# Softmax maxima transposed by halves of the queries in a two-row transformer stack, with both rows unrolled and x loaded one row ahead

## The diff under test

- The maxima of a group are split, turned, copied and placed in two halves, by queries (c = 0 and c = 1). The first half is complete after the first `FIRST_C` blocks of pass 1. Pass 2 waits for the first half at its first step and for the second half at its fifth.
- In later groups the turns come six places after the half's last block instead of three.
- In group 0, the first half is turned inside the front (after block 20), the second half at place 4 of pass 2. The six early blocks of group 1 leave the front and are dealt among the first six places of group 0's pass 2, where group 1's blocks are shifted to follow them.
- mT, now twice as large, lies on a part of xn.
- The loop over the rows is written out. The first row's x is loaded in the prologue; the second row's, tile by tile, after the store of the tile that lay there. The barriers and the clearing of semaphores between the rows are gone.

```diff
-        mT = sb("mT", [P, 2, P], BF16)
+        mT = xn[:, 0:1, :].rearrange("p a n -> p (a n)").bitcast(BF16).rearrange("p (g c n) -> p g c n", g=2, c=CHUNKS)
...
                     lo.sp(sp)
+                    sp.dma_start(x[:], tokens(0)).then_inc(x_first, 16)
...
+        def tokens(row):
+            return io["x"][row].rearrange("(t p) n -> p t n", p=P)
...
             def sp(sp):
-                if kind == "load":
-                    xi = io["x"][bass.ds(row, 1), :, :].rearrange("o (t p) n -> p (o t) n", p=P)
-                    for t in range(TILES):
-                        sp.dma_start(x[:, t, :], xi[:, t, :]).then_inc(x_in[t], 16)
                 if norms == 0:
-                    xo = out[bass.ds(row, 1), :, :].rearrange("o (t p) n -> p (o t) n", p=P)
+                    xo = out[row].rearrange("(t p) n -> p t n", p=P)
                     for t in range(TILES):
                         sp.wait_ge(x_new, t + 1)
                         sp.dma_start(xo[:, t, :], x[:, t, :]).then_inc(stored, 16)
+                        if row + 1 < BATCH:
+                            sp.wait_ge(stored, 16 * (t + 1))
+                            sp.dma_start(x[:, t, :], tokens(row + 1)[:, t, :]).then_inc(x_next, 16)
                     sp.wait_ge(stored, 16 * TILES)
+                    if row + 1 < BATCH:
+                        sp.wait_ge(x_next, 16 * TILES)
...
-            AHEAD, TURN_LAG = 0.17, 3
+            AHEAD, TURN_LAG = 0.17, 6
...
-            last = max(i for i in range(4 * len(PASS2)) if (1, len(PASS1) - 1) in DEAL[i // 4][i % 4])
-            TURN_MAX = last + TURN_LAG
+            FIRST_C = len([b for b in PASS1 if b[0] == 0 and b[5] < 4])
+            at = lambda b: next(i for i in range(4 * len(PASS2)) if (1, b) in DEAL[i // 4][i % 4])
+            TURN_FIRST = 4
+            TURN = [min(at(b) + TURN_LAG, 4 * len(PASS2) - 1) for b in (FIRST_C - 1, len(PASS1) - 1)]
+            FIRST_DEAL, nth = [[[] for _ in range(4)] for _ in PASS2], 0
+            for i in range(4 * len(PASS2)):
+                here = DEAL[i // 4][i % 4]
+                for _ in range(sum(1 for ahead, b in here if ahead == 1) + (1 if i < EARLY else 0)):
+                    FIRST_DEAL[i // 4][i % 4].append((1, nth))
+                    nth += 1
+                FIRST_DEAL[i // 4][i % 4] += [(ahead, b) for ahead, b in here if ahead == 2]
...
             for b in range(len(PASS1)):
                 FRONT.append(("max", b))
                 if b % 2 == 1 and rest:
                     FRONT.append(rest.pop(0))
+                if b == 20:
+                    FRONT.append(("turn", 0))
-            START = len(PASS1) + EARLY
+            START = len(PASS1)
...
-                def place(g):
-                    sp.wait_ge(mT_ready, g + 1)
+                def place(g, c):
+                    sp.wait_ge(mT_ready, CHUNKS * g + c + 1)
                     for side in range(sides):
-                        of = 96 // sides
-                        sp.dma_start(aug_q[m_row + side * rows:m_row + side * rows + 3, g % SLOTS],
-                                     mT[of * side:of * side + of, g % 2, :]).then_inc(placed[g % 2], 16)
+                        of = 3 * per_c // sides
+                        sp.dma_start(aug_q[m_row + side * rows:m_row + side * rows + 3, g % SLOTS, c],
+                                     mT[of * side:of * side + of, g % 2, c, :]).then_inc(placed[c][g % 2], 16)
...
-                    if k == 0 and pair == 0:
-                        pe.wait_ge(placed[g % 2], 16 * sides * (g // 2 + 1))
+                    if j == 0 and pair == 0:
+                        pe.wait_ge(placed[c][g % 2], 16 * sides * (g // 2 + 1))
...
-                turn_max(0)
-                for b in range(EARLY):
-                    pass1(1, b)
                 pe.wait_ge(p1_free, START)
                 pe.wait_ge(mT_ready, 1)
...
-                            for ahead, b in DEAL[k][place]:
+                            for ahead, b in pl.deal(g)[k][place]:
                                 if g + ahead < groups:
                                     pass1(g + ahead, b)
-                            if 4 * k + place == TURN_MAX and g + 1 < groups:
-                                turn_max(g + 1)
+                            if g == 0 and 4 * k + place == TURN_FIRST:
+                                turn_max(0, 1)
+                            if 4 * k + place in TURN and g + 1 < groups:
+                                turn_max(g + 1, TURN.index(4 * k + place))
...
-                def minus_max(g):
+                def minus_max(g, c):
                     dve.wait_ge(p1_free, n1[0])
                     m = mx[:, g % 2]
-                    settle(dve.tensor_tensor(m[:, 0, 4:, :], m[:, 0, 4:, :], m[:, 1, 4:, :], ALU.max))
+                    if c:
+                        settle(dve.tensor_tensor(m[:, 0, 4:, :], m[:, 0, 4:, :], m[:, 1, 4:, :], ALU.max))
...
-                dve.wait_ge(v_kept, TILES)
-                dve.memset(ps[:, ACC, :], 0.0).then_inc(clean, 1)
-                minus_max(0)
-                keep_max(0)
-                for b in range(EARLY):
-                    maxima(1, b)
+                    elif what == "turn":
+                        dve.wait_ge(v_kept, TILES)
+                        dve.memset(ps[:, ACC, :], 0.0).then_inc(clean, 1)
+                        keep_max(0, 0)
                     elif what == "max":
                         maxima(0, n)
+                        if n == pl.FIRST_C - 1:
+                            minus_max(0, 0)
+                minus_max(0, 1)
...
-        with nc.Fori(0, BATCH) as row:
+        for row in range(BATCH):
...
-            nc.all_engine_barrier()
-            engines = [nc.sync, nc.scalar, nc.vector, nc.gpsimd, nc.tensor]
-            for i, s in enumerate(old):
-                engines[i % len(engines)].sem_clear(s)
-            old.clear()
-            nc.all_engine_barrier()
+        nc.all_engine_barrier()
+        engines = [nc.sync, nc.scalar, nc.vector, nc.gpsimd, nc.tensor]
+        for i, s in enumerate(old):
+            engines[i % len(engines)].sem_clear(s)
+        old.clear()
+        nc.all_engine_barrier()
```

More of the change, by code:

```diff
@@ L256, in prologue @@
             with Phase(nc, old) as ph:
-                ld_small, ld_idx, ld_fc, idx_clear, id_ready = [ph.sem(n) for n in ("ld_small", "ld_idx", "ld_fc", "idx_clear", "id_ready")]
+                ld_small, x_first, ld_idx, ld_fc, idx_clear, id_ready = [ph.sem(n) for n in ("ld_small", "x_first", "ld_idx", "ld_fc", "idx_clear", "id_ready")]
                 lut_parts, diag_ready, hit_ready, decoding, kept_hi, kept_lo, lo_stored = [
@@ L322, in _ @@
                     sp.wait_ge(ld_small, 16 * len(small))
+                    sp.wait_ge(x_first, 16)
                 @block.gpsimd
@@ L503, in _, with row_tiles @@
                         turn_weights(1, j)
-        def row_tiles(ph, name, kind, w=None, bias=(), norms=1, split=None, before=None, row=None, hidden=None):
+        def tokens(row):
+            return io["x"][row].rearrange("(t p) n -> p t n", p=P)
+        def row_tiles(ph, name, kind, w=None, bias=(), norms=1, split=None, before=None, row=0, hidden=None):
             LATE = 2 if norms == 2 else 3
             sem = lambda s: ph.sem(f"{name}_{s}")
-            x_in = [sem(f"x_in{t}") for t in range(TILES)] if kind == "load" else None
             turned_in, attnT_ready, po_ready, x_new = sem("turned_in"), sem("attnT_ready"), sem("po_ready"), sem("x_new")
@@ L519, in row_tiles @@
             var_ready, sd_ready, n_ready = ([sem(f"{s}{j}") for j in range(2)] for s in ("var_ready", "sd_ready", "n_ready"))
+            x_next = sem("x_next") if norms == 0 else None
             lag = 2 + norms
@@ L597, in pe @@
                         late(pe)
-                    if kind != "load" and t < TILES:
+                    if kind != "there" and t < TILES:
                         project(t)
@@ L614, in residual @@
                 def residual(t):
-                    if kind == "load":
-                        dve.wait_ge(x_in[t], 16)
+                    if kind == "there":
                         return
@@ L982, in plan @@
                 DEAL[at // 4][at % 4].append((ahead, b))
-            last = max(i for i in range(4 * len(PASS2)) if (1, len(PASS1) - 1) in DEAL[i // 4][i % 4])
-            TURN_MAX = last + TURN_LAG
+            FIRST_C = len([b for b in PASS1 if b[0] == 0 and b[5] < 4])
+            at = lambda b: next(i for i in range(4 * len(PASS2)) if (1, b) in DEAL[i // 4][i % 4])
+            TURN_FIRST = 4
+            TURN = [min(at(b) + TURN_LAG, 4 * len(PASS2) - 1) for b in (FIRST_C - 1, len(PASS1) - 1)]
+            assert EARLY < FIRST_C and TURN_FIRST < TURN[0] < TURN[1]
+            FIRST_DEAL, nth = [[[] for _ in range(4)] for _ in PASS2], 0
[5 more added lines that the diff above has]
+                FIRST_DEAL[i // 4][i % 4] += [(ahead, b) for ahead, b in here if ahead == 2]
```

(82 more changed lines are left out.)

## What the kernel has to compute

```python
# 16, 32 and 16 heads of 16, 8 and 16 features
scores = jnp.einsum('bhqd,bhkd->bhqk', Q, K) / jnp.sqrt(d)
scores = jnp.where(causal, scores, -jnp.inf)       # the second one adds c[q] - c[k] of forget gates
attn = jax.nn.softmax(scores, axis=-1)
out = jnp.einsum('bhqk,bhkd->bhqd', attn, V)
```

## The kernel as it stood

| | before |
|---|---|
| time, median of 3 runs | 2015.16 us (2013.95 to 2021.14) |
| the profiled execution's own time | 2016.65 us |
| its span | 2015.0 us |
| PE busy | 1738.0 us (86%) |
| DVE busy | 1368.7 us (68%) |
| ACT busy | 1053.4 us (52%) |
| POOL busy | 243.9 us (12%) |

### Its profile

The page is one execution under the profiler, slowest core; times in us unless marked ns, Lnnn a source line. Parts: engine busy times, 40 slices in busy tenths (PEclk is TensorE's granted clock), DMA queues, the critical chain, the costliest instruction groups (busy, mean ns, idle before and its releaser), DMA issues. The chain is left out here.

```text
span 2015.0 us, 33167 instructions
## 1 busy us (share of the span) xinstructions
PE 1738.0 (86%) x12188; PEld 956.3 (47%) x12196; DVE 1368.7 (68%) x2953; ACT 1053.4 (52%) x1845; POOL 243.9 (12%) x389
## 2 busy tenths in 40 slices
PE   7778989989998998977767898988999899898777
PEld 5633337534443753436453343753444376343646
DVE  6658835388884648838755883538888464883876
ACT  6443664436667433655444366443666743365544
POOL 0020220000000001125142022000000000123514
PEclk9987999979999997998887899997999999799888
DMA  7046010311100136000103600031110013600010
GB/s 230 29 120 92 2 38 9 100 50 35 35 3 4 43 103 89 2 1 1 32 23 109 103 2 24 22 97 53 35 32 5 2 45 92 100 2 1 1 31 22
DMA packets 60669, 91.59 MB, mean 45 GB/s; under 512 B 12724, under 2 KB 46564, under 8 KB 59748
## 3 DMA queue, kind: packets, MB, share of 16 engines
q1 hardware_dynamic: 60504, 89.42, 18.5%
HBM read 65.04 MB, written 23.56 MB: 44 GB/s over the span
## 5 line engine op out<-in xcount | busy, mean ns | idle before, releaser
L1559 DVE TENSOR_REDUCE mx<-ps 128x1 f32<-128x512 f32 (+4 forms) x1248 | 731.8, 645 | 140.3 <-PE ps L1329 114.7
L1537 ACT ACTIVATE probs<-ps 128x1024 f32<-128x1024 f32 (+3 forms) x640 | 492.1, 824 | 358.8 <-PE ps L1354 259.1
L1323 PE MATMUL ps<-arena_k,arena_q 61*128 61x512 bf16 (+7 forms) x1536 | 423.4, 351 | 22.9 <-DVE mx L1559 15.0
L1354 PE MATMUL ps<-arena_q,arena_k 99*128 99x512 bf16 (+7 forms) x1536 | 342.8, 332 | 17.7 <-DMA arena_q<-mT 7.4
L1387 PE MATMUL ps<-probs,v_aug 128*9 128x512 f32 (+7 forms) x2560 | 272.3, 498 | 13.0 <-ACT u_sb L1525 11.5
L1323 PEld LDWEIGHTS ps<-arena_k,arena_q 96*128 96x128 bf16 (+1 forms) x1536 | 128.8, 100 | 321.1 <-DVE mx L1559 230.0
L1329 PE MATMUL ps<-masks 64*128 64x128 bf16 (+5 forms) x1120 | 193.4, 243 | 0.0
L1354 PEld LDWEIGHTS ps<-arena_q,arena_k 99*128 99x128 bf16 (+1 forms) x1536 | 116.8, 97 | 124.2 <-ACT probs L1537 43.8
L680 ACT ACTIVATE sd<-var 128x1 f32<-128x1 f32 x144 | 29.2, 203 | 227.7 <-DVE var L633 227.7
L1329 PEld LDWEIGHTS ps<-masks 64*128 64x128 bf16 (+1 forms) x1120 | 102.7, 104 | 36.6 <-issue 7.9
L1600 DVE RECIPROCAL rec<-ps 128x16 f32<-128x16 f32 x64 | 16.1, 251 | 152.4 <-PE ps L1396 152.4
(11 more groups left out here) (189 smaller groups left out, 2964.0 us busy)
## 6 DMA issues: line engine op xcount, KB each, us to landing
parts_scratch<-arena_q SPq DMA_DIRECT2D x30, 384.0 KB, 3.9
arena_q<-parts_scratch SPq DMA_DIRECT2D x72, 128.0 KB, 8.0
wL_lo<-wlo_scratch SPq DMA_DIRECT2D x4, 2144.0 KB, 7.8
parts_scratch<-attn_tok SPq DMA_DIRECT2D x12, 384.0 KB, 2.7
arena_k<-parts_scratch SPq DMA_DIRECT2D x12, 384.0 KB, 7.2
wA<-in_wA SPq DMA_DIRECT2D x3, 1024.0 KB, 7.5
arena_q<-parts_scratch SPq DMA_DIRECT2D x48, 64.0 KB, 2.7
arena_k<-parts_scratch SPq DMA_DIRECT2D x12, 256.0 KB, 8.9
```

The costliest lines, as they stand in the source:

```text
L1323: mm = pe.matmul(bank[:, h, :], aug_q[r0:r0 + rows1, s, t // 4, slot + h, t % 4 * P:(t % 4 + 1) * P], aug_k[r0:r0 + rows1, s, half, slot + ...
L1354: return pe.matmul(ps[:, bank + a, 0:N], aug_k[r0:r0 + rows2, s, j // 4, slot, j % 4 * P:(j % 4 + 1) * P], aug_q[r0:r0 + rows2, s, c, slot ...
L1537: act.activation(prob(i)[:, :, 0:N], ps[:, b:b + 2, 0:N], ACT.Exp, scale=scale).then_inc(exp_done, 1)
L1559: dve.tensor_reduce(mx[:, g % 2, half, t, h0:h0 + per], ps[:, bank, 0:per * n].rearrange("p (h n) -> p h n", h=per), AX, ALU.max).then_inc ...
```

## Forecast, written ahead of the run

The prediction took TensorE as the busy engine (86% of the span), idle where maxima are turned. Gains of 12 + 20 + 5 + 2 = 39 us, cut to 34 for new waits, gave 2015.2 - 34 = 1981 us, range 1966 to 1999.

## Measured

The kernel now needs 2.4% more time.

| | before | after |
|---|---|---|
| time, median (4 runs each) | 2018.15 us | 2064.57 us |
| ratio, 95% interval | | 1.0241 [1.0223, 1.0259] |
| span of the profiled execution | 2015.0 us | 2062.6 us |
| PE / DVE / ACT busy | 1738.0 / 1368.7 / 1053.4 us | 1767.3 / 1401.4 / 1058.7 us |

The change made the kernel slower by 2.4%. mT lies on xn, so a placing reads "arena_q<-xn".

A forecast was written before the change was run, and what follows sets the result against it.

The forecast's parts named there:

- new waits at the second turn: TensorE waiting at the added turn of a group's second half; should eat some of the 39 us, leaving 34 us.
- Fronts: Start of each of the six attention segments, up to pass 2: 2 us net gain each, 12 us in all.
- Pass 2 sooner: At each front, pass 2 can start after group 0's last maximum, about 6 us earlier.
- What comes back inside group 0: The six early blocks moved from the front into group 0's pass 2: about 2.5 us of TensorE at full clock.
- Later turns: 26 turns outside the fronts: about 27 us idle hidden, some 7 us back for second transpose and VectorE steps: 20 us.
- The strongest way to the other side: Twice as many VectorE splits stall pass 1's banks in all 32 groups by 2 us: 2040 us; slower given 0.04.
- Rows: Between the rows, 5 us of VectorE's 9.95 us idle for x; first row's load hidden in the prologue, 2 us.
- the alternation of store and load in one queue: Between the rows, store and load alternate tile by tile, so only 5 us of VectorE's 9.95 us idle was counted.

## Review

### Why the prediction was wrong

**The main cause of the slowdown: a small transfer that TensorE needs at once was put behind loads for later groups in the one DMA queue.** The second half of group 0's maxima is wanted at the fifth step of pass 2, but its placing stands in SyncE's program after the loads of groups 2 and 3. TensorE waited 40.4 us for it in six places (2.4 to 13.8 us each). With that one line moved ahead of the loads, and nothing else, the kernel took 2025.37 us instead of 2064.57. With the placings of group 1 also ahead of the last load, its ratio to the kernel before fell to 0.9974 [0.9957, 0.9991] from the change's 1.0241: 2.7%, or some 54 us, hung on the order in that queue.

The delay had two forms. In the second attention the queue's issue was late: 56 small transfers took from 418.94 to 446.1 us to issue, 0.49 us each, while the DMA engines were busy only 0.18 to 0.23 of the time, and the placing let TensorE go on 2.8 us after its issue began. The Trainium skill, page "DMA: Bandwidth & Descriptors", section "Issuing engines are not separate DMA queues", says that the time on the sequencer to start a DMA "is usually small relative to the DMA itself". In this stretch it set the pace, as one issue followed another at 0.49 us each and left the DMA engines idle for four fifths of the time; the measured figure decides here. In the first attention the issue was prompt (178.35, with the maxima copied at 178.3), but the transfer landed only in time for TensorE to go on at 186.52, when the loads issued before 169.4 had drained; the DMA engines' busy share was full (1.04 and 1.05) until the wait began at 183.67. The same page, section "Queues, rings and completion order", says that each engine consumes its descriptors in ring order; this wait agrees with that, though no run here split it from plain sharing of the engines.

Point by point:

- **The sum had no term for the queue.** It went through TensorE and VectorE, took it that the later turn and the placing by halves would hide what the turns had cost, and allowed 5 us in all for new waits at the second turn. That was the step that failed: the second half's placings alone cost 40.4 us of waiting. The forecast was 34 us faster (1981 us); the change was 46 us slower (2064.57 us against 2018.15).
- **Fronts: 2 us net each, 12 us in all, was forecast; 6 us came.** Pass 2 sooner, the first half of the step, held: with the placings of groups 0 and 1 moved ahead of the loads, the six fronts fell by 29 us, 4.9 each (191.9 to 162.7), where 6 less 2 for the split ahead of the last maximum were counted. What comes back inside group 0 was too small: 2.5 us a segment were counted for the six blocks, and in that kernel the first chunks (group 0's first half in pass 2) grew by 3.9 each, 81.9 to 105.3 us in all: 2.6 in the second attention and 4.6 in the other two. No run separates why. Fronts and first chunks together went from 273.8 to 268.0 us. The first scores of pass 2 still waited 15.8 us in six places for VectorE's last maxima.
- **Later turns: 20 us was forecast, and they cost 8 us** (the chunks of pass 2 behind group 0 went from 688.9 to 697.3 us in the changed kernel). The idle time of TensorE was real, but uneven, and it was counted as free once removed. In the kernel before, TensorE waited 2.6 us for split and placing at the last turn of the second attention, about 1 us at its usual turns, and 0.2 us at a usual turn of the first. In the second attention VectorE was busy 89% of the steady state, and the second split there moved the wait from the turn to pass 1: 3.3 + 0.9 us of waits in four groups went, and 6.2 us came. Only at the last turn of each segment did the step gain: the chunk that holds it, with VectorE busy 66% of the time in the second attention, became 1.5 us shorter there. The six such chunks fell by 8.2 us, and all the others behind group 0 rose by 16.6. With group 0's second placing ahead of the loads, one split and an earlier turn for each later group again made the kernel 5.8 us faster (2019.53 us against 2025.37). The strongest way to the other side that the prediction named, splits that stall pass 1, was thus there, but at about 0.8 us a split in that stretch (6.2 us over eight splits), where it had counted 2 us a group, and not as the main cause.
- **Rows: 7 us was forecast, and 5.8 us measured** with the rows written out alone (2009.41 us; ratio 0.9963 [0.9948, 0.9978]). This step held, the alternation of store and load in one queue included: it leaves 4.48 of the 9.95 us between the rows.

With the placings of groups 0 and 1 ahead of the loads that they do not need, the whole change (0.9974 of the time before) is no faster than its row part alone (0.9963). So the halves of the maxima gained nothing that these runs can tell from zero.

What stays open is how the loss of the halves in later groups splits between the second split and the later turn, which were undone together, and what halves for group 0 and the last group alone would give with every placing ahead of the loads: no run has that.

### What to carry to other kernels

When a change makes a consumer need a result earlier or in pieces, walk the program of the queue that carries it, and ask what stands ahead of each small transfer at that moment, in issue time and in bytes; put what is wanted soonest first, and check what the load that is moved back will then stand in front of. Ask also how full the engine is that is waited for. Here, where VectorE was 89% busy, splitting its work moved TensorE's wait elsewhere; where VectorE was 66% busy, the wait fell from 2.6 to 1.1 us and the time with it.

### What the hardware showed that was not expected

A wait can cost TensorE more than its length. In the first attention of the changed kernel TensorE was granted 1.00 (2.4 GHz) in the 5.32 us ahead of its 2.85 us wait for the placing, 0.84 in the wait, and 0.50 (1.2 GHz) over the next 5.48 us, in which it was busy throughout. With group 0's second placing moved ahead of the loads, the clock stayed at 1.00 there; that kernel, the stretch from 174 to 198 us:

```profile
core 0: us, PE busy (x) PEld busy (x) DVE busy (x) ACT busy (x) POOL busy (x), PEclk, DMA share, GB/s
174.00:198.00 24.00, 23.04 (x163) 8.90 (x160) 21.98 (x44) 14.88 (x19) 3.61 (x9) 1.00 0.85 115
```

An estimate from these rows: 5.48 us at half the clock lose 2.7 us, which with the wait of 2.85 us comes near the 5.5 us by which the first chunk there shrank (24.1 to 18.6). In all, moving that placing shortened the six first chunks by 53.1 us (158.8 to 105.7), though the waits in them added up to 40.4 us. Some 11 of the 13 us between lie in the first and third attentions. In the second, the clock had been low ahead of the wait as well (0.54), so its 0.50 over the 4 us behind the wait is not the wait's doing alone. No run here changed the clock by itself.

And issue alone can hold a queue: 56 transfers of 6 to 48 KB took 27 us of SyncE's queue with the DMA engines at a fifth of their time.
